# A four-layer hybrid on one core: sixteen hidden buffers and groups of eight outputs in the expert stages, Newton's steps on 128 partitions, Haar products read from PSUM

### What does this kernel compute?

```python
x = _L0_conv_ref(x, ...)                 # 1x1 convolutions, softmax over pooled positions, batch norm
x = _L1_conv_ref(x, ...)                 # sign weights: 3x3 and 1x1 convolutions
t = _to_tokens(x)                        # (8, 256, 64)
t = t + _L2_attn_ref(_ln_t(t), ...)
t = t + _L2_ffn_ref(_ln_t(t), ...)
t = t + _L3_attn_ref(_ln_t(t), ...)
t = t + _L3_ffn_ref(_ln_t(t), ...)

def _L2_ffn_ref(x, gate_w, gate_b, W1, b1, W2, b2):          # 8 experts, 2 of them chosen
    probs = softmax(xf @ gate_w + gate_b); top2_vals, top2_idx = top_k(probs, 2)
    cw = zeros.at[rows, top2_idx].add(top2_vals)
    def step(acc, (w1, bb1, w2, bb2, we)):
        h = gelu(xf @ w1 + bb1)                              # 64 -> 128
        return acc + we[:, None] * (h @ w2 + bb2)            # 128 -> 64
def _L3_ffn_ref(x, gate_w, gate_b, w1, w2, w3):              # 16 experts, 2 of them chosen
    hidden = silu(x @ w1[e]) * (x @ w2[e])
    out = sum_e dispatch[:, e] * (hidden @ w3[e])

def _L3_attn_ref(x, W_Q, W_V, W_O):
    WK = pinv(W_Q)
    q, k, v = x @ W_Q, x @ WK.T, x @ W_V.T
    q, k = l2_normalize(apply_rope(q)), l2_normalize(apply_rope(k))
    near = where(0 <= s - t <= 16, q k^T / 8, -inf)
    far = W_h ((W_h^T q) (W_h^T k)^T / 8) W_h^T              # 7 Haar vectors over the 256 tokens
    attn = where(near_mask, near, far), causal (s <= t), / sqrt(visible)
    y = variance_scaled_softmax(attn) @ v
    return y @ W_O.T
```

### What was edited?

- Both expert stages: the ring has 16 buffers; the eight new ones lie in arrays that are free by then (theta_qk, probT_rot). TensorE runs 16 hidden chunks ahead, then eight outputs and eight hidden chunks in turn. The bias products of the first stage come after its fourth output instead of before the first.
- GpSimd splits w2 only once the first layer's probabilities are ready, and w3 only once the gates of the first expert stage are.
- Haar attention: queries and keys are copied out of PSUM in larger pieces; the squares read the copies; VectorE's cosine products read PSUM; the values are copied in two pieces instead of eight. At its end the sums for pown come before the copies for pdia, and the additions to T are reordered.
- Newton's steps work on 128 partitions: nsA, nsX and nsY hold the matrix twice, with the factors scaled for it, and one of the three products has 128 columns instead of 64.

```diff
+RING, GROUP = 16, 8
...
-    put("newton", np.tile(np.stack([-f * f, 2 * f], axis=1).reshape(1, -1), (P, 1)))
+    put("newton", np.tile(np.stack([-f * f / 4, f], axis=1).reshape(1, -1), (P, 1)))
...
-        nsA = sb("nsA", [C, C])
-        nsAT = sb("nsAT", [C, C])
-        nsX = sb("nsX", [C, 2, C])
-        nsY = sb("nsY", [C, C])
-        nsZ = sb("nsZ", [C, C])
-        nscoef = sb("nscoef", [C, PAIRS, 2])
-        nsc = sb("nsc", [C, 4])
+        nsA = sb("nsA", [P, C])
+        nsAT = sb("nsAT", [P, 2, C])
+        nsX = sb("nsX", [P, 3, C])
+        nsY = sb("nsY", [P, 2, C])
+        nsZ = sb("nsZ", [P, C])
+        nscoef = sb("nscoef", [P, PAIRS, 2])
+        nsc = sb("nsc", [P, 4])
...
-        ones64 = sb("ones64", [C, C])
+        ones64 = sb("ones64", [C, P])
...
+        hid += [a[:, k * CHUNK:(k + 1) * CHUNK] for a in (theta_qk, probT_rot) for k in range(4)]
...
-            load(nsA[:], io["q3"][0:C, :], "ns_loaded")
-            load(nsAT[:], io["q3T"], "ns_loaded")
+            load(nsA[:], io["q3"], "ns_loaded")
+            for row in range(2):
+                for col_ in range(2):
+                    load(nsAT[C * row:C * row + C, col_], io["q3T"], "ns_loaded")
...
+        def projected(half, pair=None):
+            first = (4, 0)[half]
+            first, last = (first, first + 4) if pair is None else (first + 2 * pair, first + 2 * pair + 2)
+            return ps[:, first:last, 0:384].rearrange("p b (g c) -> p b g c", g=2)
...
-                gp.wait_ge(S("qk_evac"), 4 * (half + 1))
+                gp.wait_ge(S("qk_evac"), 2 * (half + 1))
...
-                gp.tensor_tensor(nsZ[:], ident[0:C, 0:C], nscoef[:, s, 1:2].broadcast_to([C, C]),
+                gp.tensor_tensor(nsZ[:], con("fold"), nscoef[:, s, 1:2].broadcast_to([P, C]),
...
+            gp.wait_ge(S("f_prob_ready"), 2)
...
+            gp.wait_ge(S("gates_ready"), 1)
...
-                gp.tensor_tensor(hid[kk % 8], hid[kk % 8], gate_rows[slot][:, c * CHUNK:(c + 1) * CHUNK],
+                gp.tensor_tensor(hid[kk % RING], hid[kk % RING], gate_rows[slot][:, c * CHUNK:(c + 1) * CHUNK],
...
-                if kk >= 8:
-                    act.wait_ge(S("f2_out_chunk"), kk - 7)
-                act.activation(hid[kk % 8], ps[:, kk % 4, :], ACT.Gelu,
+                if kk >= RING:
+                    act.wait_ge(S("f2_out_chunk"), kk - RING + 1)
+                act.activation(hid[kk % RING], ps[:, kk % 4, :], ACT.Gelu,
...
-            for q in range(0, TILES, 2):
-                act.wait_ge(S("qkv_ready"), q // 2 + 1)
-                z = ps[:, projection_bank(q), 0:384].rearrange("p (g c) -> p g c", g=2)
-                act.activation(QK[:, :, q:q + 2].rearrange("p a t h c -> p t a (h c)"),
-                               z[:, :, 0:P].rearrange("p g (a c) -> p g a c", a=2),
-                               ACT.Copy).then_inc(S("qk_evac"), 1)
-                act.activation(squares[:, :, q:q + 2].rearrange("p a t h c -> p t a (h c)"),
-                               z[:, :, 0:P].rearrange("p g (a c) -> p g a c", a=2),
-                               ACT.Square).then_inc(S("squared"), 1)
+            for half in range(2):
+                for pair in range(2):
+                    act.wait_ge(S("qkv_ready"), 4 * half + 2 * pair + 2)
+                    for a in range(2):
+                        ins = act.activation(
+                            QK[:, a, 8 * half + 4 * pair:8 * half + 4 * pair + 4].rearrange("p (b g) h c -> p b g (h c)", g=2),
+                            projected(half, pair)[:, :, :, a * C:(a + 1) * C], ACT.Copy)
+                    ins.then_inc(S("qk_evac"), 1)
+                act.wait_ge(S("qk_evac"), 2 * half + 2)
+                for a in range(2):
+                    act.activation(squares[:, a, 8 * half:8 * half + 8], QK[:, a, 8 * half:8 * half + 8],
+                                   ACT.Square).then_inc(S("squared"), 1)
...
+            def as_weights(a):
+                return a.rearrange("p d c -> p (d c)")
...
-                pe.matmul(ps[0:C, 6, 0:C], nsAT[:], nsX[:, 1, :], start=True,
+                pe.matmul(ps[:, 6, 0:C], as_weights(nsAT[:]), nsX[:, 2, :], start=True,
...
-                pe.matmul(ps[0:C, 6, 2 * C:3 * C], nsX[:, 0, :], nsY[:], start=True, stop=True)
-                pe.matmul(ps[0:C, 6, C:2 * C], nsY[:], nsX[:, 0, :], start=True,
+                pe.matmul(ps[:, 6, 3 * C:4 * C], as_weights(nsX[:, 0:2, :]), nsY[:, 0, :], start=True, stop=True)
+                pe.matmul(ps[:, 6, C:3 * C], as_weights(nsY[:]), as_weights(nsX[:, 0:2, :]), start=True,
...
-                pe.matmul(ps[half, bank, :], out2[:, e, 0:C], hid[kk % 8], start=False,
+                pe.matmul(ps[half, bank, :], out2[:, e, 0:C], hid[kk % RING], start=False,
...
+            pe.wait_ge(S("out_loaded"), 64)
...
-            for kk in range(4, 8):
+            for kk in range(4, RING):
...
-            pe.wait_ge(S("out_loaded"), 64)
-            pe.wait_ge(S("gT_ready"), 2)
-            for o in range(2):
-                if o == 1:
-                    pe.wait_ge(S("b2_even_done"), 1)
-                h = slice(C * o, C * o + C)
-                for c in range(CHUNKS):
-                    half, bank = sums_of(c)
-                    mm = pe.matmul(ps[half, bank, :].rearrange("p (t o n) -> p t o n", o=2, n=P)[:, :, o, :],
-                                   b2two[h, :], gT[h, 2 * c:2 * c + 2, :], start=False, stop=False,
-                                   skip_group_check=True)
-                if o == 0:
-                    mm.then_inc(S("b2_even_done"), 1)
-            pe.wait_ge(S("out_loaded"), 64)
-            for k in range(0, CHUNKS * EXP2, 4):
-                for kk in range(k, k + 4):
+            def biases():
+                pe.wait_ge(S("out_loaded"), 64)
+                pe.wait_ge(S("gT_ready"), 2)
+                for o in range(2):
+                    if o == 1:
+                        pe.wait_ge(S("b2_even_done"), 1)
+                    h = slice(C * o, C * o + C)
+                    for c in range(CHUNKS):
+                        half, bank = sums_of(c)
+                        mm = pe.matmul(ps[half, bank, :].rearrange("p (t o n) -> p t o n", o=2, n=P)[:, :, o, :],
+                                       b2two[h, :], gT[h, 2 * c:2 * c + 2, :], start=False, stop=False,
+                                       skip_group_check=True)
+                    if o == 0:
+                        mm.then_inc(S("b2_even_done"), 1)
+            for k in range(0, CHUNKS * EXP2, GROUP):
+                for kk in range(k, k + GROUP):
...
-                for kk in range(k + 8, k + 12):
+                    if kk == 3:
+                        biases()
+                for kk in range(k + RING, k + RING + GROUP):
...
-                pe.matmul(ps[half, bank, :], out3[:, e, :], hid[kk % 8], start=False,
+                pe.matmul(ps[half, bank, :], out3[:, e, :], hid[kk % RING], start=False,
...
-            for kk in range(2, 8):
+            for kk in range(2, RING):
...
-            for k in range(0, CHUNKS * EXP3, 4):
-                for kk in range(k, k + 4):
+            for k in range(0, CHUNKS * EXP3, GROUP):
+                for kk in range(k, k + GROUP):
...
-                for kk in range(k + 8, k + 12):
+                for kk in range(k + RING, k + RING + GROUP):
...
-            pe.wait_ge(S("v3_ready"), 8)
+            pe.wait_ge(S("v3_ready"), 2)
...
-            pe.matmul(ps[0:C, 7, C:C + 1], ones64[:], nsc[:, 0:1], start=True,
+            pe.matmul(ps[:, 7, C:C + 1], ones64[:], nsc[0:C, 0:1], start=True,
...
-            pe.matmul(ps[:, 6, 0:C], eyedup[:], nsX[:, 0, :], start=True, stop=True).then_inc(S("pinv_done"), 1)
+            pe.matmul(ps[:, 6, 0:C], eyedup[:], nsX[0:C, 0, :], start=True, stop=True).then_inc(S("pinv_done"), 1)
...
-                tt(by_round(m_a, half), queries_keys(0, half), rotary("cos"), ALU.mult)
-                step(tt(by_round(m_d, half), queries_keys(1, half), rotary("cos"), ALU.mult))
+                z = projected(half)
+                cos = con("cos").rearrange("p (u g c) -> p u g c", u=U, g=G)
+                for u in range(U):
+                    for a, dst in ((0, m_a), (1, m_d)):
+                        ins = tt(by_round(dst, half).rearrange("p j (u g c) -> p j u g c", u=U, g=G)[:, :, u],
+                                 z.rearrange("p (j u) g c -> p j u g c", u=U)[:, :, u, :, a * C:(a + 1) * C],
+                                 cos[:, u].unsqueeze(1).broadcast_to([P, J // 2, G, C]), ALU.mult)
+                step(ins)
...
-                dve.wait_ge(S("squared"), 4 * half + 4)
+                dve.wait_ge(S("squared"), 2 * half + 2)
...
-            for q in range(0, TILES, 2):
-                dve.wait_ge(S("squared"), q // 2 + 1)
-                z = ps[:, projection_bank(q), 0:384].rearrange("p (g c) -> p g c", g=2)
-                dve.tensor_copy(V3[:, q:q + 2, :], z[:, :, P:192]).then_inc(S("v3_ready"), 1)
```

(61 more changed lines are left out.)

### Where does the old version spend its time?

The page is one execution under the profiler, slowest core; times in us unless marked ns, Lnnn a source line. Parts: engine busy times, 40 slices in busy tenths (PEclk is TensorE's granted clock), DMA queues, the critical chain, the costliest instruction groups (busy, mean ns, idle before and its releaser), DMA issues.

```text
span 436.4 us, 6932 instructions
## 1 busy us (share of the span) xinstructions
PE 361.1 (83%) x2145; PEld 241.9 (55%) x2147; DVE 291.8 (67%) x691; ACT 218.2 (50%) x545; POOL 190.2 (44%) x186
## 2 busy tenths in 40 slices
PE   4567269999999999998659699757258799999996
PEld 1453157777777778775446244454046356555552
DVE  2958876777777777876692566889897354444453
ACT  1524268767777776777226155450334244334432
POOL 4300025445455454545291000050100598888985
PEclk9866659999999999999956699968578999999999
DMA  7805000000000000000000992000000866445521
GB/s 236 176 0 194 0 0 1 2 2 3 0 0 0 0 0 0 0 1 2 2 0 6 361 336 74 2 0 2 1 0 11 300 217 204 178 172 187 192 96 48
DMA packets 16697, 32.79 MB, mean 75 GB/s; under 512 B 5728, under 2 KB 9504, under 8 KB 16672
## 3 DMA queue, kind: packets, MB, share of 16 engines
q1 hardware_dynamic: 16672, 32.49, 22.1%
HBM read 31.76 MB, written 0.72 MB: 74 GB/s over the span
## 4 chain that ended last, share of the span: by engine, by line
PE 61%; DVE 20%; ACT 8%; issue 6%; DMA 2%; POOL 1%; POOLq 1%; SPq 0%; DVEq 0%; ACTq 0%
PE ps L999 12%; PE ps L843 7%; PE ps L1007 6%; PE ps L870 6%; PE ps L854 6%; PE ps L958 4%; PE ps L950 3%; ACT va_vb L607 3%; DVE xn L1495 2%; DVE ln L1477 2%; DVE XS L375 2%; DVE negmax L1547 2%; PE ps L819 1%; PE ps L891 1%; PE ps L820 1%
## 5 line engine op out<-in xcount | busy, mean ns | idle before, releaser
L494 POOL TENSOR_TENSOR va_vb<-va_vb,rowinv 128x512 f32<-128x512 f32 x64 | 67.1, 1049 | 74.3 <-DVE rowinv L1554 74.3
L999 PE MATMUL ps<-XS,w3hl 128*128 128x512 f32 x256 | 65.7, 410 | 0.7 <-ACT gT L578 0.7
L721 ACT ACTIVATE wy<-ps 128x512 f32<-128x512 f32 x64 | 38.2, 598 | 56.1 <-PE ps L999 56.1
L607 ACT ACTIVATE va_vb<-ps,negmax 128x256 f32<-128x256 f32 x128 | 59.4, 471 | 10.6 <-DVE negmax L1547 10.2
L999 PEld LDWEIGHTS ps<-XS,w3hl 128*128 128x128 f32 x256 | 48.0, 193 | 23.0 <-DVE hid_g L1639 5.7
L1547 DVE TENSOR_REDUCE negmax<-ps 128x2 f32<-128x512 f32 x64 | 44.0, 688 | 10.2 <-PE ps L843 9.1
L843 PE MATMUL ps<-keys_gates,xcur 128*128 128x256 f32 x256 | 48.1, 311 | 2.2 <-DVE keys_gates L1539 2.2
L458 POOL TENSOR_TENSOR xn<-T,lnc 128x512 f32<-128x512 f32 x4 | 4.2, 1041 | 96.5 <-DVE lnc L1485 96.5
L843 PEld LDWEIGHTS ps<-keys_gates,xcur 128*128 128x128 f32 x256 | 35.7, 195 | 14.7 <-issue 8.1
L854 PE MATMUL ps<-consts,va_vb 128*128 128x128 f32 x256 | 40.5, 280 | 2.7 <-POOL va_vb L494 2.3
L870 PE MATMUL ps<-pT,vproj 128*64 128x256 f32 x256 | 34.5, 392 | 0.0
(11 more groups left out here) (305 smaller groups left out, 747.5 us busy)
## 6 DMA issues: line engine op xcount, KB each, us to landing
pT<-gates_row SPq DMA_DIRECT2D x18, 512.0 KB, 4.8
vproj<-gates_row SPq DMA_DIRECT2D x16, 512.0 KB, 4.7
gate_row_keys<-gates_row SPq DMA_DIRECT2D x14, 512.0 KB, 4.7
early<-in_f_in SPq DMA_DIRECT2D x1, 2048.0 KB, 9.1
consts<-in_consts SPq DMA_DIRECT2D x1, 816.0 KB, 5.0
x<-in_x SPq DMA_DIRECT2D x1, 512.0 KB, 3.9
w2raw<-in_f_in SPq DMA_DIRECT2D x1, 512.0 KB, 3.5
out<-in_f_out SPq DMA_DIRECT2D x1, 512.0 KB
```

What stands on the lines that cost most here:

```text
L494: gp.tensor_tensor(prob[:, n % 4], prob[:, n % 4], rowinv[:, n % 4, :].unsqueeze(2).broadcast_to([P, U, N]), ALU.mult).then_inc(S("p_scale ...
L607: ins = act.activation(prob[:, n % 4, u, :], ps[:, 1 + n % 2, u * N:(u + 1) * N], ACT.Exp, bias=negmax[:, n % 4, u:u + 1], accum_out=rowsu ...
L721: act.activation(act_out[:, kk % 2, :], ps[:, 2 * (kk % 3), :], ACT.Silu).then_inc(S("f3_act"), 1)
L999: mm = pe.matmul(ps[:, 2 * (kk % 3) + w, :], w3hl[:, s, e, w * HID:(w + 1) * HID], XS[:, c * CHUNK:(c + 1) * CHUNK], start=(s == 0), stop= ...
```

### What were the times without the change?

| | before |
|---|---|
| median of 3 runs | 439.65 us (437.44 to 440.09) |
| the profiled execution: time, span | 438.31 us, 436.4 us |
| PE busy (matmul) | 361.1 us (83%) |
| DVE, ACT, POOL busy | 291.8, 218.2, 190.2 us |
| chain that ended last | PE 61%, DVE 20%, ACT 8%, issue 6% |
| granted clock from 95 to 130 us, and from 300 to 340 us | 1.00, 0.74 |
| one product of 128x512 on DVE in the chain (L1622) | 0.70 us |
| first expert stage, first output to last | 244.21 to 273.35 us |
| second expert stage, first hidden chunk to the end | from 334 us |

### What did the forecast say?

On the path: TensorE's waits at expert starts, VectorE operations overlapping long GpSimd ones, and the Haar start. 2.5 + 3 + 1 + 2 + 1.5 + 1.5 + 1.5 = 13 us, so 439.65 - 13 = 426.6 us, range 419 to 433.

### What happened to the run time?

Faster: a run takes 4.8% less time than it did.

The kernel takes 418.67 us (median, 416.06 to 419.81) against 439.63 us before: ratio 0.952, 95% interval 0.947 to 0.958. That is 21 us less where 13 us were forecast.

What follows compares the result with a forecast made beforehand.

Steps and rivals of the forecast that it cites:

- The layer norm beside the split of w3: Second layer norm: xn took 2.49 us against 1.43 us in the third; moving GpSimd's weight split should return 1.5 us.
- The wait in the second expert stage: Start of the second experts: TensorE idles 2.41 us; sixteen buffers, with the slower first outputs, should save 3 us.
- the shape changes of both stages: Both expert stages: longer groups mean fewer changes of matmul shape on TensorE, an estimated 1 us.
- The first expert stage: Start of the first experts: TensorE idles 4.18 us; hidden chunks fill it, bias products cost about 1.5 us later; gain 2.5 us.
- counter-case: First experts: the split of w3 holds VectorE's gated products, so the stage gains nothing; part of the slower case, chance 0.02.
- The split of w2: Convolutions: the two f_prob products took 3.46 us where such two take 1.4 us; moving the split should return 2 us.
- The Haar attention: Start: fewer value copies and earlier cosines, 1.5 us; end: reordering frees pown's product from GpSimd's diagonal product, 1.5 us.
- Newton's steps: Softmax attention, 128 partitions instead of 64x64: a shape change less against a longer product, counted as zero.
- the prediction's way to a slower kernel: Newton 5 us dearer, first experts gaining nothing, lower clock 10 us more, some 5 us gained elsewhere: 450 us; slower 0.02.
- the middle part: Of the slower case: the split of w3 holds VectorE's gated products, so the first expert stage gains nothing.

### Why the change gave 21 us and not 13: points of the prediction

The main cause is the ring of sixteen hidden buffers. In the new kernel with eight buffers and groups of four the time was 430.71 us, 12.0 us more than 418.67 us: that is the ring and its longer groups together. With sixteen buffers and groups of four it was 421.23 us, so the ring alone is worth 9.5 us. The gain stands in the second expert stage, where the ring takes away waits at the start and the end (118.27 us with eight buffers against 110.43 us with sixteen). In the first expert stage the same pair of traces shows 3.9 us, which is no more than that stage varies by itself; what the ring saves there, other parts of the change take back.

The second cause is GpSimd's split of w3, which no longer lies beside VectorE's products of two SBUF operands. The four products of xn in the second layer norm took 7.00 us and take 1.43 us, and the part from that norm to the gates is 6.55 us shorter; with the split put back they took 6.99 us again. The split costs time at its new place too: put back, the kernel took 421.96 us, so the move is worth 3.3 us net.

The rest, by the two traces, is 2.5 us in the convolutions, 2.0 us in the softmax attention and 3.3 us in the Haar attention.

- **The layer norm beside the split of w3 was put at 1.5 us; it gave 6.55 us.** This is the step that failed most. The prediction took the layer norm's products to have lost about 1 us to the split: it compared 2.49 us with 1.43 us, but the 2.49 us were the tail of a piece that began before the window of the view; the piece is 7.00 us for four products. The split also held the comparison in the gate, 1.27 us against 0.29 us, which is the other 1 us. The mechanism was right, the row was misread. Some of this gain was spent again in the first experts (third point).
- **The wait in the second expert stage was put at 3 us and the shape changes of both stages at 1 us; the second stage alone gave 8.2 us** from its first hidden chunk behind the gates (100.45 us before, 92.27 us after). The forecast counted the 2.41 us of idle time and little else. Behind that wait the first four outputs followed GpSimd's gated products of 1.25 us each and took 4.58 us instead of 1.87 us, which is 2.7 us more; and the last eight outputs took 4.87 us (428.33 to 433.20) where eight take 3.58 us, 1.3 us more. Together 6.4 us of waits, of which the kernel after keeps 1.0 us. The remaining 2.8 us go with fewer rounds and longer groups: eight chunks take 11.63 us in groups of four and 11.27 us in groups of eight. Groups of eight alone were worth only 1.1 us in this stage, since a burst of eight outputs brings the 1.0 us of wait back. Changing between 128x128 and 128x64 products costs time in the trace; the Trainium skill, page "TensorEngine Tiling (Array Packing)", section "Key Properties", says that a change of tiling mode drains the engine. The trace agrees in direction (0.36 us for one round less); no run here parts a drain from other costs of the change.
- **The first expert stage was put at 2.5 us; it gave nothing (0.2 us lost).** The prediction named as its counter-case that the split would hold VectorE's first gated products. That happened: 2.28 and 3.06 us for two products that take 1.28 us alone, and the first four outputs took 6.7 us instead of 3.8 us (a late gate row has 0.29 us of it). The bias products cost 2.65 us instead of the 1.5 us reckoned. The wider ring seems to work here: with eight buffers, groups of four and the split where it is now, the stage from the second to the third layer norm took 62.64 us, against 58.77 us with sixteen buffers and groups of four, though other traces of this stage differ by as much. Moving the split behind the eighth gated product gave 422.43 us: VectorE then lost 11.9 us on ten products. The split of w3 has a price in all three places that were tried; behind the gates most of it lies in the 10 us in which VectorE waits for the gate rows.
- **The split of w2 was put at 2 us; the convolutions gave 2.5 us**, by the reason given: the two products of f_prob took 3.46 us before, 1.29 us after and 4.27 us with the old place restored, and the next transposes now start 0.84 us after the first one begins. From the start of these products to the first layer norm it was 31.91 us before and 29.67 us after, so 2.2 us are the change and 0.3 us lie ahead of it. The median with the old place restored (419.82 us) is too close to settle the size.
- **The Haar attention was put at 1.5 us for its start and 1.5 us for its end; it gave 2.1 and 1.2 us.** The value sums on TensorE start 1.1 us earlier, measured from the third layer norm, as the values are copied in two pieces. The value products themselves took 6.1 us and take 5.1 us, and that is luck: the granted clock over them was 0.60 before and 0.72 after, 6.10 x 0.60 and 5.10 x 0.72 are the same 3.7 us, and in the six other kernels, whose Haar attention is the same as after, they took 5.1 to 6.7 us. So the start gave 1.1 us by the change, less than forecast. At the end, the product for pown no longer lies beside GpSimd's diagonal product (2.03 us before, 0.28 us after); about half a microsecond of that comes back as waits. The Haar parts were read from the two traces alone.
- **Newton's steps were put at zero; they gave 2.0 us.** With these steps alone put back on 64 partitions the attention took 161.57 us instead of 159.56 us. The longer product costs TensorE more (302 ns for 128 columns against 218 to 242 ns for 64), but with a product of 64x64 the four transposes behind it take 0.59 us instead of 0.44 us and the product itself 0.26 us instead of 0.17 us, and that weighs more. The prediction had named a shape change less and the longer product, and took them as equal without a price for the first.

Of the prediction's way to a slower kernel (wider Newton steps 5 us dearer, nothing gained in the first experts, 10 us more at TensorE's lower clock) only the middle part came. The granted clock was at 0.50, the 1.2 GHz level, around the first outputs of the first experts in both kernels. Before, it fell at 240.9 us, when TensorE had been idle from about 240 us, and was back at 1.00 by 248 us; after, it fell between 233 and 234 us, behind 2.18 us of idle time, and was back at 1.00 by 240.9 us. The stretch is about as long, but now TensorE has work in most of it.

### What carries over to other kernels?

Before a duration is read from a view that was cut by a window, look at the whole piece: a long wait shows as a short one at the edge. Where a pipeline starts behind a late input, count not only the idle time before the first item but also the items that follow at the slower producer's pace, and the same at the end; the ring of sixteen with groups of four covered all three here, and groups of eight brought 1.0 us of it back. A long GpSimd operation on SBUF is best put where VectorE waits or works from PSUM; a place with idle VectorE time on average isn't enough if each operation is held for the whole length of the other.

### What did the runs show of the hardware that was not expected?

- GpSimd operations of 1024 columns hold VectorE's operations with two SBUF inputs nearly for their whole length, and not those that read one input from PSUM. In the kernel before, beside the same split, the subtractions with one PSUM input (XS, L375) took 0.42 to 0.44 us as in the stages without it. After, the product with pown, which reads PSUM, took 1.23 us beside GpSimd's diagonal product of 1.90 us, and 1.22 us before without it. The Trainium skill, page "SBUF — State Buffer", section "SBUF: two separate sides", says that VectorE and GpSimd share a port pair as an exclusive lock, held for the whole instruction, against VectorE operations with two SBUF inputs; the rows agree, with 7.00 us instead of 1.43 us. GpSimd is slowed as well: its subtraction takes 2.35 to 2.40 us alone or beside lighter work and 2.67 to 2.71 us among the gated products.
- The same stage can take 4 us more or less without a change in it. From the second to the third layer norm the kernel after took 57.25 us and the one with Newton's steps on 64 partitions 61.43 us. In the first the granted clock was back at 1.00 at 240.9 us, in the second it stayed at 0.50 from 244.5 to 250.5 us, and the bias products took 2.71 us and 4.01 us. In both, TensorE had waited for the first gated products before the clock fell: 2.18 us of idle time in the first, 3.15 and 1.68 us in the second. The gate rows from HBM vary as well: VectorE waited 10.15 us for the first of them in the kernel after and 10.6 to 11.9 us in the other kernels. How much of the 4 us each makes isn't parted by these runs.
